# Outputs of the first batches begin before all of W is folded; stores move to GpSimd's queue

**Profile.** How to read it: one execution, slowest core, us unless ns; L and a number is a source line. 1 busy time by engine, 2 the same in 40 slices (tenths; PEclk the granted TensorE clock), 3 DMA queues, 4 the chain that set the end, 5 groups by cost and what they waited for, 6 DMA issues and landing times.

```text
span 264.9 us, 2878 instructions
## 1 busy us (share of the span) xinstructions
PE 241.8 (91%) x1113; PEld 104.0 (39%) x1113; DVE 129.8 (49%) x265; ACT 24.8 (9%) x47; POOL 7.5 (3%) x21
## 2 busy tenths in 40 slices
PE   7299999999999999999999987997994899599993
PEld 3144673333425333543444432542441254144441
DVE  0201011210113344993993990794695089329984
ACT  0300001210220140000000000100100000001000
POOL 2001000000000000000000000000000000000000
PEclk9889999999999999999999997999999799889999
DMA  5989999999973543089999999999999999974976
GB/s 219 340 344 421 428 419 424 417 416 426 416 276 114 207 158 160 1 280 372 432 419 387 365 416 306 421 403 339 382 335 416 298 407 360 428 306 163 389 309 256
DMA packets 16111, 88.56 MB, mean 334 GB/s; under 512 B 2210, under 2 KB 4386, under 8 KB 6626
## 3 DMA queue, kind: packets, MB, share of 16 engines
q1 hardware_dynamic: 14690, 87.50, 84.4%
q10 hardware_dynamic: 1312, 0.62, 0.9%
q0 software_dynamic: 96, 0.26, 0.3%
HBM read 54.82 MB, written 33.55 MB: 334 GB/s over the span
## 4 chain that ended last, share of the span: by engine, by line
PE 64%; DMA 26%; DVE 6%; SPq 1%; issue 1%; ACT 0%
PE g_ps L483 22%; DMA out<-x_sb 17%; PE out_ps L551 15%; PE bx_ps L521 9%; PE g_ps L551 7%; DMA x_sb<-xT 6%; DVE x_sb L453 3%; PE out_ps L504 3%; PE out_ps L499 3%; DMA m_sb<-A 2%; PE tok_ps L529 2%; PE tok_ps L559 1%; DVE z_sb L444 1%; PE tok_ps L568 1%; SPq L170 1%
## 5 line engine op out<-in xcount | busy, mean ns | idle before, releaser
L551 PE MATMUL out_ps<-zt_sb,m_sb 128*128 128x512 f32 x172 | 79.8, 598 | 0.0
L453 DVE SCALAR_TENSOR_TENSOR x_sb<-out_ps,bias_sb,x_sb 128x512 f32<-128x512 f32 x86 | 61.0, 746 | 26.2 <-PE out_ps L551 23.7
L483 PE MATMUL g_ps<-x_sb,a_sb 128*128 128x512 f32 x128 | 59.0, 612 | 4.9 <-DVE a_sb L176 4.9
L551 PEld LDWEIGHTS out_ps<-zt_sb,m_sb 128*128 128x128 f32 x172 | 31.5, 190 | 38.2 <-issue 34.6
L521 PE MATMUL bx_ps<-x_sb,b_sb 128*32 128x512 f32 x256 | 33.9, 676 | 12.3 <-DMA x_sb<-xT 12.3
L453 DVE SCALAR_TENSOR_TENSOR x_sb<-g_ps,bias_sb,x_sb 128x512 f32<-128x512 f32 x42 | 30.4, 746 | 21.9 <-PE g_ps L551 20.7
L551 PE MATMUL g_ps<-zt_sb,m_sb 128*128 128x512 f32 x84 | 40.3, 598 | 0.0
L483 PEld LDWEIGHTS g_ps<-x_sb,a_sb 128*128 128x128 f32 x128 | 24.2, 195 | 37.5 <-issue 37.5
L407 DVE COPY m_sb<-out_ps 128x512 f32<-128x512 f32 x14 | 9.0, 686 | 37.6 <-PE out_ps L504 37.6
L521 PEld LDWEIGHTS bx_ps<-x_sb,b_sb 128*32 128x32 f32 x256 | 9.1, 122 | 35.9 <-issue 35.9
L551 PEld LDWEIGHTS g_ps<-zt_sb,m_sb 128*128 128x128 f32 x84 | 15.4, 190 | 19.5 <-issue 18.1
(11 more groups left out here) (57 smaller groups left out, 70.2 us busy)
## 6 DMA issues: line engine op xcount, KB each, us to landing
x_sb<-xT SPq DMA_DIRECT2D x32, 1024.0 KB, 8.8
out<-x_sb SPq DMA_DIRECT2D x24, 1024.0 KB, 10.6
x_sb<-WT SPq DMA_DIRECT2D x16, 1024.0 KB, 9.5
out<-x_sb SPq DMA_DIRECT2D x15, 512.0 KB, 3.3
m_sb<-EgT SPq DMA_DIRECT2D x1, 1088.0 KB, 7.1
b_raw<-B SPq DMA_DIRECT2D x8, 128.0 KB, 4.5
be_sb<-BeT SPq DMA_DIRECT2D x1, 1024.0 KB, 10.5
out<-x_sb SPq DMA_DIRECT2D x2, 256.0 KB, 2.9
```

The costliest lines, as they stand in the source:

```text
L453: dve.scalar_tensor_tensor(out=x, in0=out_bank[n % OUT_BANKS][:, :], scalar=bias_sb[:, c:c + 1], in1=x, op0=ALU.add, op1=ALU.add).then_inc ...
L483: mm = pe.matmul(g_ps[q % 2][:, :], a_sb[:, c, :, :].rearrange("p b r -> p (b r)"), w_ring[:, s, i, :], start=(c == 0), stop=(c == CH - 1))
L551: pe.matmul(out_bank[n % OUT_BANKS][:, :], m_sb[:, c // QC, b, (c % QC) * P:(c % QC + 1) * P], zt_sb[:, b % 2, :], start=True, stop=True). ...
```

**Old kernel.**

| what | before |
|---|---|
| median of 3 runs (lowest to highest) | 265.99 us (264.08 to 267.17) |
| the profiled execution's own time | 266.56 us |
| its span | 264.9 us |
| mean granted TensorE clock | 0.973 |
| TensorE busy | 241.8 us (91%) |
| VectorE busy | 129.8 us (49%) |
| ScalarE busy | 24.8 us (9%) |
| GpSimd busy | 7.5 us (3%) |
| moved by DMA | 88.56 MB, mean 334 GB/s over the span |

**Computes.**

```python
c = einsum('bnr,bor->bno', einsum('bni,bri->bnr', x, B[ids]), A[ids])  # rank 16, one adapter per batch
logits = c @ W_gate.T                        # 8 experts
route = top 2 of softmax(logits), scaled to sum 1
h = einsum('bnd,erd->bner', c, A_experts)    # 8 x 16
out = x + c @ W.T + b_base + einsum('bner,eor->bno', h * route, B_experts)
```

**Modification.** The W ring moves from four x slots into the half of M that batches 4 to 7 use, so that 12 x slots are free from the start. M's sets get a new order: three quarters for batches 0 to 3 come first. TensorE's program computes the first 12 of 16 output tiles of batches 0 and 1, and 8 of batch 2, before the last quarter's set is there, and then the rest; sets for batches 4 to 7 are placed between the outputs up to batch 4. ScalarE copies all four banks of a set (VectorE copied two of them). GpSimd's queue issues the stores, in the order in which the quarters of outputs get done, and the sync engine issues only loads. Small tiles are placed anew, and each tile has a fixed PSUM bank in a table. The diff, cut to its core:

```diff
-W_FIRST = 8
-OUT_BANKS = 6
-WARM_UP = 4
+Z_SLOTS = 3
+WARM_UP = 6
...
+STORE_ORDER = (quarters(0, 0, 1, 2) + quarters(1, 0, 1, 2) + quarters(2, 0, 1) + quarters(0, 3) + quarters(1, 3)
+               + quarters(2, 2, 3) + [(b, q) for b in range(3, BATCH) for q in range(QUARTERS)])
+X_SLOT = {}
+X_TURN = {}
+for k in range(BATCH * QUARTERS):
+    at = divmod(k, QUARTERS)
+    X_SLOT[at] = k if k < X_SLOTS else X_SLOT[STORE_ORDER[k - X_SLOTS]]
+    X_TURN[at] = 1 if k < X_SLOTS else X_TURN[STORE_ORDER[k - X_SLOTS]] + 1
+OUT_ORDER = (chunks(0, 0, 12) + chunks(1, 0, 12) + chunks(2, 0, 8) + chunks(0, 12, 16) + chunks(1, 12, 16)
+             + chunks(2, 8, 16) + [(b, c) for b in range(3, BATCH) for c in range(CH)])
...
+OUT_NUMBER = {at: n for n, at in enumerate(OUT_ORDER)}
+OUT_BEFORE = [max([m for m in range(n) if OUT_BANK[m] == OUT_BANK[n]], default=None) for n in range(BATCH * CH)]
+SETS = [(0, 0), (1, 0), (2, 0), (0, 1), (3, 0), (1, 1), (2, 1), (3, 1)]
...
-        w_ring = x_sb[:, W_FIRST:W_FIRST + QUARTERS, :, :]
-        m_sb = sb("m_sb", [P, QUARTERS, BATCH, QW])
-        early = m_sb[:, QUARTERS - 1, :, :].rearrange("p b n -> p (b n)")
+        m_sb = sb("m_sb", [P, ROUNDS, QUARTERS, STRIPS, QW])
+        w_ring = m_sb[:, 1, :, :, :]
+        early = m_sb[:, 0, 2:4, :, :].rearrange("p q s n -> p (q s n)")
...
-        m_bank = [out_ps] * 7 + [g_ps + [tok_ps, bx_ps]]
+        m_bank = [out_ps] * 4 + [g_ps + [tok_ps, bx_ps]] + [out_ps] * 3
...
+            sp.dma_start(eg_sb, EgT).then_inc(eg_loaded, 16)
             load_w(1, 0)
-            sp.dma_start(eg_sb, EgT).then_inc(eg_loaded, 16)
+            sp.dma_start(be_sb[:, :], BeT).then_inc(be_loaded, 16)
             load_w(1, 1)
             load_b(0)
             load_x(0, 0)
             load_w(1, 2)
-            sp.dma_start(be_sb[:, :], BeT).then_inc(be_loaded, 16)
+            load_x(0, 1)
             load_w(1, 3)
-            load_x(0, 1)
+            load_x(0, 2)
             load_w(2, 0)
-            load_x(0, 2)
+            load_x(0, 3)
             load_w(2, 1)
-            load_x(0, 3)
-            load_w(2, 2)
             load_b(1)
             load_x(1, 0)
+            load_w(2, 2)
+            load_x(1, 1)
             load_w(2, 3)
-            load_x(1, 1)
+            load_x(1, 2)
+            load_x(1, 3)
             load_w(3, 0)
-            load_x(1, 2)
+            load_b(2)
+            load_x(2, 0)
             load_w(3, 1)
-            load_x(1, 3)
+            load_x(2, 1)
             load_w(3, 2)
+            load_x(2, 2)
             load_w(3, 3)
-            load_b(2)
-            for q in range(QUARTERS):
-                sp.wait_ge(w_used, (QUARTERS - 1) * QUARTERS + q + 1)
-                load_x(2, q)
...
+            def refill(k):
+                slot = X_SLOT[STORE_ORDER[k]]
+                b, q = divmod(k + X_SLOTS, QUARTERS)
+                sp.wait_ge(x_stored[slot], 16 * X_TURN[STORE_ORDER[k]])
                 if q == 0:
-                    load_b(b + X_SLOTS // QUARTERS)
-                load_x(b + X_SLOTS // QUARTERS, q)
-            AHEAD = BATCH - X_SLOTS // QUARTERS
-            last = [(BATCH - 1, q) for q in range(QUARTERS)]
-            before = None
-            for b in range(BATCH):
-                for q in range(QUARTERS):
-                    if (b, q) == last[-1]:
-                        store(b, q, (QC // 2,) + (1,) * (QC // 2))
-                    elif b >= BATCH - 2:
-                        store(b, q, (QC // 2,) * 2)
-                    else:
-                        store(b, q)
-                    if before is not None and before[0] < AHEAD:
-                        refill(*before)
-                    before = b, q
-            for q in range(QUARTERS):
-                sp.wait_ge(x_stored[x_slot(BATCH - 3, q)], 16 * x_turn(BATCH - 3, q))
-                sp.wait_ge(x_stored[x_slot(BATCH - 2, q)], 16 * (x_turn(BATCH - 2, q) + 1))
-                pieces = 3 if q == QUARTERS - 1 else 2
-                sp.wait_ge(x_stored[x_slot(BATCH - 1, q)], 16 * (x_turn(BATCH - 1, q) - 1 + pieces))
+                    load_b(b)
+                load_x(b, q)
+            REFILLS = BATCH * QUARTERS - X_SLOTS
+            for k in range(REFILLS):
+                refill(k)
...
+            stores = [0] * X_SLOTS
+            def store(b, q, pieces=(QC,)):
+                slot = X_SLOT[b, q]
+                c = 0
+                for n in pieces:
+                    pool.wait_ge(out_ready, OUT_NUMBER[b, q * QC + c + n - 1] + 1)
+                    pool.dma_start(out[b, q, :, c:c + n, :], x_sb[:, slot, c:c + n, :]).then_inc(x_stored[slot], 16)
+                    c += n
+                    stores[slot] += 1
+            for b in range(B_SLOTS + 1):
+                double_b(b)
+            for k, (b, q) in enumerate(STORE_ORDER):
+                if k % QUARTERS == 0 and B_SLOTS < k // QUARTERS + 2 < BATCH:
+                    double_b(k // QUARTERS + 2)
+                if k == BATCH * QUARTERS - 1:
+                    store(b, q, (QC // 2,) + (1,) * (QC // 2))
+                elif b >= BATCH - 2:
+                    store(b, q, (QC // 2,) * 2)
+                else:
+                    store(b, q)
+            for slot in range(X_SLOTS):
+                pool.wait_ge(x_stored[slot], 16 * stores[slot])
...
-                for s in range(2):
-                    act.activation(m_sb[:, q, g * STRIPS + s, :], m_bank[n][s][:, :], ACT.Copy).then_inc(m_act, 1)
+                for s in range(STRIPS):
+                    act.activation(m_sb[:, g, q, s, :], m_bank[n][s][:, :], ACT.Copy).then_inc(m_ready, 1)
...
-            for q, g in ((0, 0), (0, 1), (1, 0), (1, 1), (2, 0)):
-                copy_m(q, g)
             dve.wait_ge(tables_ready, 3)
             routing(0)
-            for q, g in ((2, 1), (3, 0), (3, 1)):
-                copy_m(q, g)
-            for b in range(BATCH):
-                finish(b, range(0, 6))
-                if b < BATCH - 1:
-                    routing(b + 1)
-                finish(b, range(6, CH))
+            finish(0, 0, 8)
+            routing(1)
+            finish(0, 8, 12)
+            finish(1, 0, 4)
+            routing(2)
+            finish(1, 4, 12)
+            finish(2, 0, 8)
+            finish(0, 12, 16)
+            finish(1, 12, 16)
+            routing(3)
+            finish(2, 8, 16)
+            for b in range(3, BATCH - 1):
+                first = 4 if b < 5 else 5
+                finish(b, 0, first)
+                routing(b + 1)
+                finish(b, first, CH)
+            finish(BATCH - 1, 0, CH)
...
+            def outputs_left(b, c):
+                pe.wait_ge(out_ready, OUT_NUMBER[b, c] + 1)
+            def set_copied(q, g, strips=STRIPS):
+                pe.wait_ge(m_ready, STRIPS * SETS.index((q, g)) + strips)
+            def multiply_out(b, first, end):
+                for c in range(first, end):
+                    n = OUT_NUMBER[b, c]
                     if c == 0:
                         pe.wait_ge(zt_ready, b + 1)
-                    if n == 0:
-                        pe.wait_ge(m_act, 2 * 7)
-                        pe.wait_ge(m_dve, 2 * 7)
-                    if n == 4:
-                        pe.wait_ge(m_act, 2 * 8)
-                        pe.wait_ge(m_dve, 2 * 8)
-                    if n >= OUT_BANKS:
-                        pe.wait_ge(out_ready, n - OUT_BANKS + 1)
-                    pe.matmul(out_bank[n % OUT_BANKS][:, :], m_sb[:, c // QC, b, (c % QC) * P:(c % QC + 1) * P], zt_sb[:, b % 2, :],
-                              start=True, stop=True).then_inc(out_done, 1)
+                    if OUT_BEFORE[n] is not None:
+                        pe.wait_ge(out_ready, OUT_BEFORE[n] + 1)
+                    pe.matmul(out_bank[OUT_BANK[n]][:, :], m_sb[:, b // STRIPS, c // QC, b % STRIPS, (c % QC) * P:(c % QC + 1) * P],
+                              zt_sb[:, b % Z_SLOTS, :], start=True, stop=True).then_inc(out_done, 1)
+            def multiply_out_behind(q, g, b, first):
+                for k in range(STRIPS):
+                    assert OUT_BANK[OUT_NUMBER[b, first + k]] == k
+                    set_copied(q, g, k + 1)
+                    multiply_out(b, first + k, first + k + 1)
...
             multiply_m(0, 0)
             multiply_w(1, 3)
-            multiply_m(0, 1)
             multiply_w(2, 0)
+            set_copied(0, 0)
             multiply_m(1, 0)
             multiply_w(2, 1)
+            multiply_b(0)
             multiply_w(2, 2)
-            multiply_m(1, 1)
-            multiply_w(2, 3)
-            multiply_w(3, 0)
-            multiply_m(2, 0)
-            multiply_b(0)
-            multiply_w(3, 1)
             pe.wait_ge(head_ready, 1 + ROUNDS)
             multiply_head(0)
+            multiply_w(2, 3)
+            turn_z(0)
+            multiply_w(3, 0)
+            set_copied(1, 0)
+            multiply_out(0, 0, 4)
+            pe.wait_ge(g_ready, 3)
```

(188 more changed lines are left out.)

20 lines of the change are left out of this document (5 added, 15 removed), and 5 rows, old and new, of the table OUT_BANK.

**After the run.** The kernel now needs 5.2% less time.

The changed kernel takes 254.15 us (median of 4 runs, 250.91 to 257.88), the kernel before 265.72 us (median of 4, 264.08 to 267.17). Some executions of one kernel fall into a slower state, as two of the changed kernel's four did (255.54 and 257.88 us), and a ratio is taken from the others alone: it is 0.948, with a 95% interval of 0.937 to 0.959. The change makes the kernel faster by about 5%. The profiled execution took 252.76 us, with a span of 251.1 us, where the one of before took 266.56 us with a span of 264.9 us.

The account below looks back on a forecast made before the run. The prediction took TensorE to set the end, all but undisturbed, once idle DMA time was filled: 266 us less 15.5 us of waiting for x and 2 us of slow products gave 248.5 us, range 243 to 257 us.

Parts of the forecast that it names:

- The limit: Between 80 and 115 us TensorE is busy and DMA mostly idle: about 22 us of transfer time lost, later returning as waits.
- early outputs: Outputs of batches 0 to 2 ahead of W's last quarter: stores and refills begin some 18 us earlier, filling idle DMA time.
- The sum of the waiting: Up to batch 7: 15.5 us of waiting for x removed, and about 2 us more from an evenly fed TensorE.
- 15.5 us of waiting: Batch 7 starts at 229.95 us; undisturbed batches of 18.84 us would bring it to 214.4 us.
- slow products on x: Last batch's products on x took 5.30 us where 3.57 us was usual; even feeding gives back about 2 us.
- the end: After VectorE's last output: the prediction's sum has no term for a change there.
- The rival: GpSimd's stores land some 8 us slower, delaying refills of batches 5, 6 and 7: about 268 us; no separate chance given.
- the separate queues: Stores no longer sit in one queue with the refills; no size of its own given.

**Why the prediction was right, and where its sum was short.**

**The main cause.** The changed kernel takes 254.15 us where the kernel before takes 265.72 us because TensorE no longer waits for x: it stood idle for x for 12.3 us before, in four waits, and for none after. Before, the chain of waits left TensorE at 145 us, and from 152 us on it went twice over stores and refills of x slots; after, it is TensorE's alone from 11 us to the last output, which is done at 243.33 us instead of 261.61 us. Each of the two parts of the change takes away much of that by itself: from TensorE's first product to the last output the profiled executions took 249.9 us before, 236.8 us with all stores put back on the sync engine (the new order alone), 238.3 us with nothing but the stores moved to GpSimd, and 232.3 us with both. That is 13.1 and 11.6 us alone and 17.6 us together: about 7 us could be had by either. The 11.6 us are the least sure of these, since that execution was the fastest of four, 4.2 us under their median.

**The limit was named rightly.** The prediction said that about 22 us of transfer time are lost between 80 and 115 us, that they come back later as waits for x, and that early outputs fill that stretch. The DMA engines' share there went from 0.45 and 0.28 to 0.85 and 0.57. Holding GpSimd's stores back until about 103 us, with all else as changed, brought the idle stretch back (a share of 0.04 between 85 and 105 us), and 5.3 us of waiting for x with it: the time from the first product to the last output grew from 232.3 to 238.3 us and the kernel's to 258.30 us. So with two queues the early stores are worth about 6 of the 17.6 us. Some 12 of the 22 us were filled, and that was enough. Stores began 24.4 us earlier (77.8 against 102.2 us), not 18.

**The sum of the waiting was sized rightly, its parts were not.** The prediction had 15.5 us of waiting until batch 7's x is there and about 2 us for slow products on x behind the last wait, 17.5 us. The time from the first product to the last output became 17.6 us shorter, and batch 7's products on x begin at 213.35 us, where 214.4 us was forecast. But the 15.5 us are not all waiting: the trace of before has 12.3 us of idle time for x, and products on x that take 4.8 us more in all than after, as those behind three of the four waits were slow. The granted clock fits: before, it was 0.66 to 0.67 of full speed from 160 to 165, 205 to 210 and 230 to 235 us, each time right behind a wait, that is, at the lower of its two levels for part of the stretch, and the products on x behind the last wait took 5.30 us; after, it was 1.00 in every window from 20 to 240 us, and they took 3.62 us.

**The term that was missing is the end.** The prediction came to 248.5 us and the time is 5.6 us above it, within its range of 243 to 257 us. The sum took the end over from before: 3.3 us from VectorE's last output to the end of the program. With the last stores on GpSimd's queue it is 7.8 us, in every run that had them there (7.8 to 7.9 us in four kernels), and 3.3 to 3.5 us in the three that ended with the sync engine's. In the changed kernel nothing moves in the last 5.1 us. With only the last batch's nine stores put back on the sync engine, the end was 3.3 us and the kernel took 246.28 us. The end is 4.5 of the 5.6 us; the rest, 1.1 us, is no more than the difference between the profiled execution (252.76 us) and the median.

The Trainium skill (DMA: Bandwidth & Descriptors, section Latency and other measured facts) gives about 1 us to the first byte for GpSimd's software path and about 0.6 us for the hardware one. By that the end would be some 0.4 us longer, an estimate from that page; here it is 4.5 us longer, and the measurement decides. Landing does not show it: GpSimd's last stores landed 2.9 to 3.3 us after issue, the sync engine's 2.6 to 3.6 us.

**The rival did not come.** The rival was that a store from GpSimd lands some 8 us later than one from the sync engine, for about 268 us in all. GpSimd's stores of 1 MB landed in 9.2 us in the median, before in 10.6 us. A price was paid, but once, at the end of the program, and not once a batch.

**What was seen as one thing was two.** The prediction gave the whole gain to the early outputs, and only one clause to the separate queues. Yet the kernel before with nothing but the stores moved to GpSimd took 262.47 us (258.24 to 264.78) where the kernel before took 269.51 us on the same chip, in spite of the longer end. One run of the kernel before reached 259.62 us there, so the size of this gain is not sure. Two things are in its trace: the chain then holds one store ahead of a late refill where it held two, and the transfers between 140 and 215 us run at 421 GB/s instead of 372. With the old waits between stores and refills put back on two queues the rate stayed at 419 GB/s, but the kernel took 265.77 us, against 267.03 us before on that chip. So how the queue's share of the gain splits between rate and order stays open.

**What to carry to other kernels.**

When transfers are late at the end, look for the stretch in which they were idle earlier, and ask which result could have been stored there; a wait moved out of a chain is worth what the next limit leaves, so two cures of one wait do not add up. Give stores and loads separate queues where each waits for the other, but let the last stores of the program go out from a queue whose end is short. Beside the way to the last output, count the end behind it: it is a term of the sum, and it changes with the engine that issues the last store.

**What the runs showed of the hardware.**

- A program whose last stores were issued by GpSimd ended 7.8 to 7.9 us after VectorE's last output (four kernels), with nothing moving in the last 5.1 us (in the changed kernel's trace); with the sync engine's it was 3.3 to 3.5 us (three kernels). What fills these microseconds is not in the trace.
- A DMA share near 1 is not one rate. Between 140 and 215 us, with stores and loads in one queue it went with 365 to 372 GB/s; with two queues it went with 419 to 421 GB/s under the old order of outputs and with 388 to 398 GB/s under the new one. Loads alone in one queue moved 421 GB/s (20 to 60 us of the kernel before).
- Issuing a store kept GpSimd busy for 0.53 us and the sync engine for 0.33 us, and in the chain of the kernel before with nothing but its stores moved to GpSimd, 2.09 us more passed twice between GpSimd's issue and the start of the transfer; with the changed kernel's first stores held back it was 5.24 us once.
